# First node stage of a four-layer graph network: twice x is added by TensorE in PSUM, and statistics and normalisation read PSUM

### Which function is being tuned?

```python
        agg = jax.ops.segment_sum(alpha * h, dst, num_segments=n)
        agg_s = agg[:, :, :AS_].reshape(n, H * AS_)
        agg_v = agg[:, :, AS_:].reshape(n, H * AV, 3)
        out = node + jnp.concatenate([agg_s @ Wps, jnp.einsum('ncx,cd->ndx', agg_v, Wpv).reshape(n, CV * 3)], axis=-1)
        return out
...
    x = _layernorm(x + _L0_gnn_ref(x, edge_attr_16, edge_attr_4, ...), axis=-1)
```

### Which lines change?

TensorE gets a second diagonal matrix, `ident2`, with 2.0 on it. In each trip of N0 it first multiplies the rows of x by it into a pair of PSUM banks (two matmuls for each bank, one of them writing the vector part in the other order), and then accumulates the products of the aggregate into the same banks. VectorE's statistics and ScalarE's normalisation read these banks in place of R, and VectorE's additions are gone. There are three pairs of banks for the sums (banks 2 to 7); the transposes have banks 0 and 1 in every trip, and run one trip ahead in place of two. The sums of trip t wait until trip t-3 has been normalised. The statistics tile `nbs` gets a second buffer, and TensorE enters the second edge stage once the last rows of N0 are normalised.

```diff
--- before.py
+++ after.py
@@ -121,6 +121,7 @@
                          coef_done=int(_l == 1), co_done=int(_l in (1, 2)), ag_done=int(_l in (1, 2)),
                          t2_done=int(_l in (1, 2)), gate_in=int(_l == 3),
                          sig_done=int(_l == 3), gpn=3)
+    PER[f"N{_l}"]["ob_used"] = int(_l > 0)
 
 for _ph, _n in dict(E0=dict(gp=1, d_norm=1, d_in=2, d_post=13, d_fin=10), E1=dict(d_in=2, d_post=5),
                     E2=dict(d_in=2, d_post=5), E3=dict(d_in=2, d_post=5),
@@ -133,7 +134,7 @@
     PER2[f"E{_l}"] = dict(gath=16 * T * (2 if _l == 0 else 1), idx=16 * (2 if _l == 0 else 1), ldr=16, scid=16,
                           scat=16 * T)
     PER2[f"N{_l}"] = {}
-AHEAD = {0: 2, 1: 2, 2: 2, 3: 2}
+AHEAD = {0: 1, 1: 2, 2: 2, 3: 2}
 PERX = {l: 32 if l == 0 else 16 for l in range(4)}
 PERA = {l: 16 for l in range(4)}
 PERY = {l: 16 for l in range(4)}
@@ -335,6 +336,7 @@
 
 
         ident = sb("ident", [128, 128])
+        ident2 = sb("ident2", [128, 128])
         ones_k = sb("ones_k", [EP, EP])
         zeros = sb("zeros", [128, 1, 784])
         dst_i = sb("dst_i", [EP, ET], i32)
@@ -452,7 +454,7 @@
         T2B = AGN
         R3 = pair("R3", [NP, T, 192])
         SGN = pair("SGN", [NP, T, 96])
-        nbs = sb("nbs", [NP, T, 6])
+        nbs = pair("nbs", [NP, T, 6])
         nmv = pair("nmv", [NP, T, 2])
         nrs = [sb(f"nrs{q}", [NP, T, 2]) for q in range(YBUF)]
         ang = sb("ang", [NP, 2 * T])
@@ -470,6 +472,10 @@
         def rows_ps(b):
 
             return ps[:, 2 * b:2 * b + 2, :].rearrange("p b f -> p (b f)")[:, 0:NTW]
+
+        def sums_ps(y):
+
+            return ps[:, 2 + 2 * y:4 + 2 * y, :]
 
         S = {n: sem(n) for n in (
             "pe_ring", "act_ring", "ob_full", "ob_evac", "ob_used", "f_done", "prod_done", "e_done", "msg_done",
@@ -781,6 +787,10 @@
             gp.wait_ge(w_zero, N_CLEAR + 12)
             gp.affine_select(out=ident[:, :], in_=ident[:, :], compare_op=ALU.not_equal, fill=1.0, base=0,
                              pattern=[[-1, 128]], channel_multiplier=1).then_inc(w_zero, 1)
+            gp.memset(ident2[:, :], 0.0).then_inc(w_zero, 1)
+            gp.wait_ge(w_zero, N_CLEAR + 14)
+            gp.affine_select(out=ident2[:, :], in_=ident2[:, :], compare_op=ALU.not_equal, fill=2.0, base=0,
+                             pattern=[[-1, 128]], channel_multiplier=1).then_inc(w_zero, 1)
             for l in range(4):
                 ph = f"E{l}"
                 if l:
@@ -1093,7 +1103,8 @@
 
                     ac.wait_ge(S["a_done"], cnt(ph, "a_done", tr))
                     for j in range(T):
-                        last = ac.activation(Y[tr.m][:, j, 0:F], R[y][:, j, 0:F], ACT.Identity,
+                        row = sums_ps(y)[:, j // 2, F * (j % 2):F * (j % 2) + F] if l == 0 else R[y][:, j, 0:F]
+                        last = ac.activation(Y[tr.m][:, j, 0:F], row, ACT.Identity,
                                              bias=nrs[y][:, j, 1:2], scale=nrs[y][:, j, 0:1])
                     last.then_inc(S["y_done"], 1)
 
@@ -1104,7 +1115,7 @@
 
                         ac.wait_ge(S["ob_full"], cnt(ph, "ob_full", tr.shift(-2)))
                     ac.wait_ge(S["pe_ring"], cnt(ph, "pe_ring", tr))
-                    ac.copy(NT[b], rows_ps(b)).then_inc(S["act_ring"], 1)
+                    ac.copy(NT[b], rows_ps(b if l else 0)).then_inc(S["act_ring"], 1)
 
                 def rest_rows(tr):
 
@@ -1143,7 +1154,7 @@
                 rows_t(Trip(0, 0))
                 if l:
                     rest_rows(Trip(0, 2))
-                rows_t(Trip(0, 1))
+                    rows_t(Trip(0, 1))
                 if l == 1:
                     sines(Trip(0, 0))
                 if l in (1, 2):
@@ -1176,7 +1187,7 @@
                 return pe.transpose(dst, src, ident[0:parts, 0:parts])
 
 
-            pe.wait_ge(w_zero, N_CLEAR + 13)
+            pe.wait_ge(w_zero, N_CLEAR + 15)
             pe.wait_ge(w_load, N_LOAD)
             tr_(psR[0:CS, 0, 0:96], wval[:, :], 96).then_inc(w_pe, 1)
             pe.wait_ge(w_act, 2)
@@ -1193,7 +1204,8 @@
                 if l:
 
                     pe.wait_ge(S["act_ring"], total(f"N{l - 1}", "act_ring"))
-                    pe.wait_ge(S["ob_used"], total(f"N{l - 1}", "ob_used"))
+                    free = "ob_used" if l > 1 else "y_done"
+                    pe.wait_ge(S[free], total(f"N{l - 1}", free))
 
                 def slot(tr, k):
 
@@ -1379,17 +1391,48 @@
                         pe.wait_ge(S["xr_done"], cnt(ph, "xr_done", tr))
                         src = X[q][:, :, 32:F]
                     pe.sem_inc(pe_go, 1)
-                    if tr.has(-2, NTRIPS):
-                        pe.wait_ge(S["act_ring"], cnt(ph, "act_ring", tr.shift(-2)))
+                    if tr.has(-AHEAD[l], NTRIPS):
+                        pe.wait_ge(S["act_ring"], cnt(ph, "act_ring", tr.shift(-AHEAD[l])))
                         pe.sem_inc(pe_go, 1)
+                    k = 2 * b if l else 0
                     for j in range(T):
-                        tr_(ps[:, 2 * b, j * NP:(j + 1) * NP], src[:, j, :], NP)
-                    tr_(ps[:, 2 * b + 1, 0:NP], XR[b][:, :], NP).then_inc(S["pe_ring"], 1)
+                        tr_(ps[:, k, j * NP:(j + 1) * NP], src[:, j, :], NP)
+                    tr_(ps[:, k + 1, 0:NP], XR[b][:, :], NP).then_inc(S["pe_ring"], 1)
 
                 for g in range(AHEAD[l]):
                     transposes(Trip(0, g))
 
+                def first_nodes(tr):
+
+                    b, q, sums = tr.b, tr.m, sums_ps(tr.y)
+                    pe.wait_ge(S4["nldx"][q], node_dma(l, tr, PERX))
+                    if tr.has(-3, NTRIPS):
+
+                        pe.wait_ge(S["y_done"], cnt(ph, "y_done", tr.shift(-3)))
+                    for k in range(2):
+                        two = sums[:, k, 0:2 * F].rearrange("p (t f) -> p t f", t=2)
+                        x2 = X[q][:, 2 * k:2 * k + 2, :]
+                        pe.matmul(two[:, :, 96:F], ident2[:, :], x2[:, :, 0:CS], start=True, stop=True)
+                        pe.matmul(two[:, :, 0:96].rearrange("p t (d c) -> p t d c", d=3), ident2[:, :],
+                                  x2[:, :, CS:F].rearrange("p t (c d) -> p t d c", d=3), start=False, stop=True,
+                                  skip_group_check=True)
+                    pe.wait_ge(S["act_ring"], cnt(ph, "act_ring", tr))
+                    if tr.has(1, NTRIPS):
+                        transposes(tr.shift(1))
+                    for j in range(T):
+                        o = F * (j % 2)
+                        pe.matmul(sums[:, j // 2, o + 32:o + F], NT[b][:, j * NP:(j + 1) * NP], nwm[l][:, :],
+                                  start=False, stop=True, skip_group_check=True)
+                    for k in range(2):
+                        dst = sums[:, k, 0:2 * F].rearrange("p (t f) -> p t f", t=2)[:, :, 0:32]
+                        last = pe.matmul(dst, NT[b][:, T * NP:NTW], nwr[l][:, 64 * k:64 * k + 64],
+                                         start=False, stop=True, skip_group_check=True)
+                    last.then_inc(S["ob_full"], 1)
+
                 def node_trip(tr):
+                    if l == 0:
+                        first_nodes(tr)
+                        return
                     b, w = tr.b, NOW[l]
                     pe.wait_ge(S["act_ring"], cnt(ph, "act_ring", tr))
                     if tr.has(-2, NTRIPS):
@@ -1852,20 +1895,7 @@
                     if tr.has(-YBUF, NTRIPS):
 
                         wait(ve, S["y_done"], cnt(ph, "y_done", tr.shift(-YBUF)))
-                    if l == 0:
-
-                        for k in range(2):
-                            ve.scalar_tensor_tensor(r[:, 2 * k:2 * k + 2, 96:F], x[:, 2 * k:2 * k + 2, 0:CS], 2.0,
-                                                    ob(b, 96, CS)[:, k], op0=ALU.mult, op1=ALU.add)
-                        for j in range(T):
-                            ins = ve.scalar_tensor_tensor(
-                                r[:, j, 0:96].rearrange("p (d c) -> p d c", d=3),
-                                x[:, j, CS:F].rearrange("p (c d) -> p d c", d=3), 2.0,
-                                NPO[b][:, j // 2, F * (j % 2):F * (j % 2) + 96].rearrange("p (d c) -> p d c", d=3),
-                                op0=ALU.mult, op1=ALU.add)
-                        ins.then_inc(S["ob_used"], 1)
-                        ve.wait_ge(S["ob_used"], cnt(ph, "ob_used", tr))
-                    elif l in (1, 2):
+                    if l in (1, 2):
                         if l == 1:
                             ve.wait_ge(S["coef_done"], cnt(ph, "coef_done", tr))
                             k = co[b][:, 0:T]
@@ -1876,7 +1906,7 @@
                         ve.wait_ge(S["ob_used"], cnt(ph, "ob_used", tr))
                         ve.wait_ge(S["t2_done"], cnt(ph, "t2_done", tr))
                         c.step(ve.tensor_tensor(r[:, :, 0:F], r[:, :, 0:F], T2B[b][:, :, :], ALU.add))
```

(7 more changed lines are left out.)

### What does the profiler show before the change?

How to read it: one execution, slowest core, us unless ns; L and a number is a source line. 1 busy time by engine, 2 the same in 40 slices (tenths; PEclk the granted TensorE clock), 3 DMA queues, 4 the chain that set the end, 5 groups by cost and what they waited for, 6 DMA issues and landing times.

```text
span 5779.6 us, 96082 instructions
## 1 busy us (share of the span) xinstructions
PE 4073.7 (70%) x19079; PEld 3130.0 (54%) x19079; DVE 4085.8 (71%) x12820; ACT 2488.5 (43%) x5292; POOL 3973.4 (69%) x4703
## 2 busy tenths in 40 slices
PE   2688888888846667776555577775555799976665
PEld 1466666666645545444555544444555455546655
DVE  2588888888869964544988845454666566658998
ACT  0233333333325543332666633333777444434555
POOL 2577777777624468886666678886888777766666
PEclk9687777777877878887655578887777899986666
DMA  5411111111158842222455422223565322225555
GB/s 182 133 36 35 35 35 35 35 35 36 30 136 232 234 109 53 53 53 72 153 164 164 151 59 55 55 55 106 185 185 185 79 60 62 61 57 179 182 182 164
DMA packets 760876, 594.36 MB, mean 103 GB/s; under 512 B 307759, under 2 KB 643135, under 8 KB 760720
## 3 DMA queue, kind: packets, MB, share of 16 engines
q1 hardware_dynamic: 603152, 449.29, 26.5%
q0 software_dynamic: 157568, 143.55, 10.5%
HBM read 361.87 MB, written 245.17 MB: 105 GB/s over the span
## 4 chain that ended last, share of the span: by engine, by line
DVE 30%; issue 20%; PE 19%; POOL 16%; DMA 6%; ACT 4%; SPq 3%; POOLq 1%; DVEq 1%; ACTq 0%
POOL agg L822 6%; PE ps L1176 5%; DVE nbs L1892 4%; PE ps L1260 3%; POOL G L792 3%; DVE R L1885 3%; DMA agg<-OUT,scid 3%; PE ps L1286 2%; DVE angk L1825 2%; POOL nrs L876 2%; PE ps L1348 2%; DMA es_in<-in_edge_attr 2%; SPq L680 2%; PE ps L1290 1%; DVE R L1878 1%
## 5 line engine op out<-in xcount | busy, mean ns | idle before, releaser
L822 POOL DMA_INDIRECT agg<-OUT,scid x800 | 1045.1, 1306 | 327.2 <-issue 255.6
L1561 DVE TENSOR_TENSOR PR<-ps,WT 128x500 f32<-128x500 f32 (+1 forms) x500 | 329.7, 676 | 710.6 <-PE ps L1348 689.9
L1176 PE MATMUL ps<-ident,X 128*128 128x128 f32 x1176 | 270.6, 373 | 693.2 <-ACT XR L1116 660.8
L1400 PE MATMUL ps<-nwm,WT 128*128 128x128 f32 (+1 forms) x3136 | 678.0, 385 | 5.2 <-DVE R L1875 4.2
L1400 PEld LDWEIGHTS ps<-nwm,WT 128*128 128x128 f32 x3136 | 627.5, 285 | 7.8 <-ACT WT L1107 5.7
L792 POOL DMA_INDIRECT G<-tab_a,gidx x400 | 519.2, 1298 | 136.3 <-issue 128.2
L1286 PE MATMUL ps<-rb,PR 128*125 128x193 f32 (+2 forms) x1600 | 540.4, 425 | 95.0 <-ACT O L1040 43.0
L1176 PEld LDWEIGHTS ps<-ident,X 128*128 128x128 f32 x1176 | 178.1, 188 | 734.7 <-issue 734.6
L792 POOL DMA_INDIRECT Y<-in_x,gidx x300 | 413.8, 1379 | 208.5 <-issue 208.2
L876 POOL TENSOR_TENSOR nrs<-nrs,mhalf 128x4 f32<-128x4 f32 x392 | 420.3, 1072 | 71.8 <-POOL nrs L875 71.8
L1176 PE MATMUL ps<-ident,es_in 125*16 125x125 f32 (+2 forms) x800 | 154.3, 329 | 365.0 <-DMA es_in<-in_edge_attr 359.9
(11 more groups left out here) (257 smaller groups left out, 10720.8 us busy)
## 6 DMA issues: line engine op xcount, KB each, us to landing
X<-tab_a SPq DMA_DIRECT2D x196, 322.0 KB, 3.6
agg<-zeros SPq DMA_DIRECT2D x24, 1568.0 KB, 19.1
AG<-agg SPq DMA_DIRECT2D x98, 384.0 KB, 3.0
tab_a<-Y SPq DMA_DIRECT2D x100, 322.0 KB, 4.0
AG<-agg SPq DMA_DIRECT2D x98, 328.0 KB, 4.4
AG<-agg SPq DMA_DIRECT2D x98, 324.0 KB, 3.4
AG<-agg SPq DMA_DIRECT2D x98, 322.0 KB, 3.3
X<-tab_b SPq DMA_DIRECT2D x98, 322.0 KB, 3.8
```

The costliest lines, as they stand in the source:

```text
L822: gp.indirect_dma_start(agg[:, :], bass.IndirectOffsetOnAxis(ap=scid[b][:, j:j + 1], axis=0), OUT[b][:, j, :], None, bounds_check=AROWS - ...
L1176: return pe.transpose(dst, src, ident[0:parts, 0:parts])
L1400: pe.matmul(NPO[b][:, j // 2, o + 32:o + w], NT[b][:, j * NP:(j + 1) * NP], nwm[l][:, :], start=True, stop=True)
L1561: ve.tensor_tensor(PR[c][0:w, :], psF[0:w, c, 0:EC], wT[tr.b][c][0:w, 0:EC], ALU.mult)\
```

### How long did it take before?

| | before |
|---|---|
| time, median of 3 | 5783.19 us (5777.97 to 5790.87) |
| profiled execution, its own time | 5781.43 us |
| its span | 5779.6 us |
| busy over the span: TensorE, VectorE, ScalarE, GpSimd | 70%, 71%, 43%, 69% |
| in 1800 to 2000 us, within N0: TensorE, VectorE, ScalarE, GpSimd busy | 124.19, 183.61, 110.08, 87.65 us |
| granted TensorE clock in that stretch | 0.80 of full |
| N0, 1600 to 2080 us: TensorE's transposes waited for VectorE's AGN | 165.0 us in 97 waits |
| N0, 1600 to 2080 us: ScalarE's copy waited for those transposes | 202.7 us in 98 waits |

### What happened to the run time?

The kernel needs nearly the same time, 0.32% more.

| | before | after |
|---|---|---|
| time, median of 6 | 5779.56 us (5775.65 to 5790.87) | 5799.78 us (5791.99 to 5805.72) |
| ratio to before, 95% interval | | 1.0032 (1.0019 to 1.0045) |
| profiled execution, its own time (span) | 5781.43 (5779.6) us | 5794.2 (5792.4) us |

The changed kernel is slower by 20 us.

The account below looks back on a forecast made before the run. The prediction took a TensorE-ScalarE ring in the first node stage as the bound: 4.6 us a trip at full clock, 6.2 at half, about 5.2 mixed, against 4.19. Over 98 trips it expected about 77 us more: 5860 us, between 5812 and 5915.

Parts of the forecast that it names:

- VectorE no longer sets the pace: First node stage: six additions, about 1.3 us, leave VectorE's 4.19 us trip, so about 2.9 us remain.
- At the full clock the ring is 4.6 us: First node stage: copy, normalisation, signal, added matmuls and transposes between TensorE and ScalarE, without overlap; 6.2 us at half clock.
- A granted clock of 0.80 means 5.2 us a trip: First node stage: clock 0.80 means about 60% of the time at full, so about 5.2 us against 4.19.
- the forecast of 77 us: Whole kernel: expected loss of about 77 us, between 44 and 98, since TensorE is busier.
- 44 us if the clock stays full: First node stage, 98 trips: the ring at full clock against the old 4.19 us a trip costs 44 us.
- The way to a faster kernel: First node stage: quicker normalisation from PSUM and full clock close the ring in about 4.0 us, about 5765 us; faster 0.10.

### Why the direction was right and the size wrong

**What made the kernel slower.** The changed first node stage is a closed ring between TensorE and ScalarE. The sums of trip t+3 take the banks of trip t, these come free when ScalarE has normalised trip t, and ScalarE does that behind its copy of trip t+3's transposes. In the middle of the stage a trip went from 4.27 to 4.62 us, and the stage ended 32 us later; the kernel took 5799.78 us against 5779.56. With nothing but ScalarE's order turned round (normalisation ahead of the copy), the changed kernel took 5680.66 us, 0.9835 of the kernel before, at 3.37 us a trip. With the copy done twice in place of once it took 5891.03 us although ScalarE was busy for half of the stage. Both show the ring and not the amount of work.

**"VectorE no longer sets the pace": right.** Its busy time in the stage fell from 92 to 60 us of 100, and it waits 1.5 us a trip for TensorE's products.

**"At the full clock the ring is 4.6 us": right.** The trace has 0.75 from transposes to copy, 0.59 to the normalisation, 1.62 of normalisation, 0.14 back to TensorE and 1.54 of matmuls over x: 4.64 us. That the sum is so close is partly luck, since its terms were off both ways: the normalisation took 1.62 us from PSUM where 1.75 from SBUF was put in, the signal 0.14 for 0.2 and the way to the copy 0.75 for 0.78, while the matmuls over x took 1.54 us where scaling by columns gave 1.32. The excess is in the two matmuls of 192 columns that write the vector part in the other order: 0.50 us each, where the scaling gave 0.40.

**"A granted clock of 0.80 means 5.2 us a trip": wrong, and this is the step that failed.** The clock of the stage before was carried over to the stage after, and the forecast of 77 us was a guess between 44 us (full clock) and 98 (this mixture). The granted clock was 1.00 from the stage's third trip (1665 us) to its last matmul, so a trip took the 4.6 us of the full clock: this step accounts for 33 of the 57 us between the 77 forecast and the 20 measured. The matmuls over x raise the clock: put alone into the kernel before, they took the stage's clock from 0.80 to 1.00 with TensorE busy 82 us of 100 in place of 62, and left the time where it was (1.0005 of before, 0.9993 to 1.0016). That they do the same in the changed kernel is the natural reading; no run takes them out of it. In the old stage TensorE worked 62 us of 100 and waited 1.6 us a trip for VectorE at 0.80. The Trainium skill, page "TensorE: Matmul & The Clock Gate", section "What's actually happening", says that "the default state is throttled, and activity releases the throttle"; this case's trace agrees, with 0.80 before and 1.00 after the matmuls were added. The clock isn't safe, though: with the copy done twice TensorE waited up to 1.7 us a trip for ScalarE, the clock was 0.88 with the same matmuls in place, and of the 91 us that this kernel lost against the changed one the longer ring accounts for about 58 and trips at the half clock for 28.

**"44 us if the clock stays full": 32 us at the stage's end.** The old pace of 4.19 us was read off one trip. Five trips of six have it, but every sixth takes 4.7 us, and the mean is 4.27: that is 8 of the 12 us. The ring's 4.62 for 4.64 us is another 2, and what is left lies in the first and last trips. With this term alone the time would have been about 5827 us (5783 and 44), inside the range of 5812 to 5915; with the measured 32 us it would have been near the lower bound.

**The remaining 12 us** (by the medians; 20 in the profiled execution) were given back in stages that the diff doesn't touch. The prediction put them at nothing without saying so, and they took the time below its range. The three later node stages were shorter by 9.5 us together in every kernel with the change. Most of it is in the third: 506.6 us in place of 513.5, and the difference is that of one GpSimd instruction there (665 against 735 ns, 98 times). The second nbs buffer alone and the ident2 tile alone left that stage at 513.6 and 513.8 us; both together were not tried. The cause of this part is not settled.

**The way to a faster kernel** that the prediction named (a full clock and a quicker normalisation, 4.0 us a trip) did not come: the clock was full, but the normalisation got quicker by 0.13 us, where 4.0 us a trip would have needed 0.6, and the matmuls over x took that back. What does make the change pay is opening the ring: 3.37 us a trip with the normalisation ahead of the copy.

### What carries over to other kernels?

When work moves from an engine that sets the pace to another one, look for the ring that the new buffers close: write down, in each engine's program order, what must happen between two uses of the same bank, and add it up. Three pairs of banks were worth little here, because the call that frees a pair stood behind a copy that waits for the latest transposes; exchanging these two calls was worth 119 us by the medians. Don't carry a stage's granted clock over to a stage in which TensorE has more to do: price the ring at the full and at the half clock, and say what each would make of the time. And take the old pace as a mean over many trips, since one trip in six was half a microsecond longer here.

### What did the runs show of the hardware that was not expected?

- The granted clock didn't go by TensorE's busy share alone. In this stage: 62 us of 100 busy at 0.80 (before), 82 at 1.00 (matmuls over x added), 77 at 1.00 (changed kernel), 100 at 1.00 (normalisation first), 76 at 0.87 (copy twice). TensorE's waits in a trip were 1.6 us on average before and 0.75 with the matmuls over x added, 1.1 in the changed kernel and up to 1.7 with the copy done twice.
- With VectorE setting the pace, the matmuls over x were free and lifted the clock from 0.80 to 1.00 without changing the time (1.0005).
- ScalarE's normalisation of 160 columns took 510 ns from SBUF and 492 from PSUM (483 with the order turned round, 501 with the copy done twice); VectorE's statistics took 319 ns from PSUM and 314 from SBUF.
- A GpSimd product of 4 columns took 665 ns in one program and 735 in another, with the same shapes and the same code of that stage.
